# An attention and FP4 feed-forward kernel: the feed-forward chain of a group issued three pieces earlier, its input normalised a group ahead, the row maxima spread anew

## The edit

The first gate and up part goes out after the first piece of a group instead of the eighth, ahead of the turn of the negated maxima; the second and third, and what uses them on ScalarE, VectorE and GpSimd, go three pieces or one to two steps earlier. The normalised input `xf` is made on GpSimd in step 9, for two groups ahead, instead of in step 0 for the next. `SHARE` has new numbers; the sum of the work is the same.

```diff
--- before.py
+++ after.py
@@ -381,7 +381,7 @@
 
 
         UNITS = [(tb, j) for tb in range(TT) for j in range(HG)]
-        SHARE = [8, 8, 7, 6, 9, 8, 9, 4, 7, 7, 10, 7]
+        SHARE = [10, 11, 1, 4, 13, 4, 7, 3, 10, 11, 9, 5]
         EARLY = len(UNITS)
         units_of, u, spent = [], 0, 0
         total = sum(tb + 2 for tb, _ in UNITS[:EARLY])
@@ -393,7 +393,7 @@
             units_of.append(range(n0, u))
         assert u == EARLY
 
-        XV_STEP, SILU_STEP, HV_STEP = 1, 5, 6
+        XV_STEP, HV_STEP = 1, 5
 
 
         EARLY_OUT, OUT_STEP = NCH * (B - 1), 3
@@ -856,30 +856,29 @@
 
                 def after(e):
 
-                    if e == 3:
+                    if e == 0:
+                        pe.wait_ge(xqT_ready, n + 1)
                         if first:
-                            pe.wait_ge(xqT_ready, 1)
                             pe.wait_ge(mT_ready, 1)
                         else:
                             pe.wait_ge(hT_ready, FT * n)
+                        gate_up(n, 0)
+                    if e == 4:
+                        pe.wait_ge(gu_taken, 3 * n + 1)
                         turn_m(n, 1)
-                    if e == 7:
+                    if e == 8:
                         pe.wait_ge(mT_ready, 2 * n + 2)
-                        pe.wait_ge(xqT_ready, n + 1)
-                        gate_up(n, 0)
-                    if e == 11:
-                        pe.wait_ge(gu_taken, 3 * n + 1)
                         gate_up(n, 1)
-                    if e == 15:
+                    if e == 12:
                         pe.wait_ge(gu_taken, 3 * n + 2)
                         gate_up(n, 2)
-                    if e == 18 and not first:
+                    if e == 16 and not first:
                         pe.wait_ge(gu_taken, 3 * n + 3)
                         down(n - 1)
-                    if e == 22 and not first:
+                    if e == 20 and not first:
                         pe.wait_ge(x2_ready, n)
                         turn_o(2 * n - 1)
-                    if e == 25 and not final:
+                    if e == 24 and not final:
                         if first:
                             pe.wait_ge(gu_taken, 3 * n + 3)
                         else:
@@ -896,7 +895,7 @@
                     if e == 32:
                         pe.wait_ge(ot_ready, 2 * n + 1)
                         turn_h(n, 0)
-                    if e == 35:
+                    if e == 36:
                         pe.wait_ge(hT_ready, FT * n + 1)
                         turn_h(n, 1)
 
@@ -907,10 +906,7 @@
                     for p in range(PIECES[k]):
 
                         score(n, par, k, p)
-                        if k == SILU_STEP + 1:
-                            turn = units if p == MIDDLE[k] else ()
-                        else:
-                            turn = units[len(units) * p // PIECES[k]:len(units) * (p + 1) // PIECES[k]]
+                        turn = units[len(units) * p // PIECES[k]:len(units) * (p + 1) // PIECES[k]]
                         for u in turn:
                             if u == 0:
                                 pe.wait_ge(stage_in, 96 * (n + 2))
@@ -1102,15 +1098,15 @@
             def act_group(n, par, first, final):
                 def after(p):
 
-                    if p == 4:
+                    if p == 1:
+                        take_gu(n, 0)
+                    if p == 5:
                         take_m(n, 1)
                     if p == 6 and not first:
                         take_o(n - 1, 1)
-                    if p == 8:
-                        take_gu(n, 0)
-                    if p == 12:
+                    if p == 9:
                         take_gu(n, 1)
-                    if p == 16:
+                    if p == 13:
                         take_gu(n, 2)
                         act.wait_ge(gu_taken, 3 * n + 3)
                         if not first:
@@ -1118,16 +1114,16 @@
                         av(sg[:, :, :], gub[:, :, 0:I1], ACT.Tanh, scale=0.5).then_inc(tanh_ready, 1)
                     if p == 18:
                         take_o(n, 0)
-                    if p == 23 and not first:
+                    if p == 21 and not first:
                         take_ot(2 * n - 1)
-                    if p == 26 and not final:
+                    if p == 25 and not final:
                         take_xq(n + 1)
                         take_m(n + 1, 0)
                     if p == 29:
                         take_ot(2 * n)
                     if p == 33:
                         take_h(n, 0, first)
-                    if p == 36:
+                    if p == 37:
                         take_h(n, 1, first)
 
                 for k, (c, s) in enumerate(STEPS):
@@ -1326,17 +1322,17 @@
                         nc.gpsimd.affine_select(out=pr, in_=pr, pattern=[[0, HG // nm], [1, P]],
                                                 compare_op=ALU.is_ge, fill=0.0, base=0,
                                                 channel_multiplier=-1).then_inc(masked, 1)
-                    if k == 0 and not final:
-                        norm_x(n + 1)
+                    if k == 9 and n + 2 < NG:
+                        norm_x(n + 2)
                     if k == 3 and not final:
                         end_x(n + 1)
                         if not (isinstance(n, int) and n < NST - 1):
                             pool.wait_ge(pv_done, NS * (n + 2 - NST))
                         load_v(n + 1, (par + 1) % NST)
-                    if k == 6:
+                    if k == 4:
                         gate_times_up(n)
-                        if not final:
-                            split_m(n + 1, 0)
+                    if k == 6 and not final:
+                        split_m(n + 1, 0)
                     if k == 7:
                         end_h(n)
                 if not final:
@@ -1344,6 +1340,7 @@
 
             norm_x(0)
             end_x(0)
+            norm_x(1)
             split_m(0, 0)
             pool.wait_ge(parts_out, 1 + 96 * NCH * B)
             fill_stacks((2,), 2)
@@ -1684,7 +1681,7 @@
             def dve_group(n, par, first, final):
                 ix = ih = 0
                 for k in range(NS):
-                    if k == 6 and not first:
+                    if k == 5 and not first:
                         add_ffn(n - 1)
                     if k == 8 and not first:
                         norm_o(n - 1, 1)
```

## The computation

```python
xn = _layernorm(x, axis=-1)                       # second layer
x = x + _L1_attn_ref(xn, ...) + _L1_ffn_ref(xn, ...)

def _L1_attn_ref(x, norm_scale, Wq, Wk, Wv, Wo):
    ...
    scores = jnp.einsum('bthd,bshd->bhts', q, k) / jnp.sqrt(jnp.float32(dh))
    scores = scores + causal[None, None, :, :]
    weights = jax.nn.softmax(scores, axis=-1)
    out = jnp.einsum('bhts,bshd->bthd', weights, v).reshape(b, seq, d)
    return out @ Wo

def _L1_ffn_ref(x, w_gate, w_up, w_down):         # fp4_linear rounds both operands
    gate = fp4_linear(x, w_gate)
    y = fp4_linear(x, w_up)
    h = jax.nn.silu(gate) * y
    return fp4_linear(h, w_down)                  # 128 -> 352 -> 128
```

## Where the time went without the edit

| | us |
|---|---|
| time, median of 3 runs | 966.99 (966.9 to 968.37) |
| the profiled execution | 968.67, its span 967.0 |
| PE busy | 779.0 (81%) |
| DVE busy | 740.8 (77%) |
| ACT busy | 494.0 (51%) |
| POOL busy | 451.4 (47%) |

### Its profile

One profiled execution on the slowest core, in us unless ns is written; L12 is line 12 of the kernel. 1 busy time (PEld: TensorE's weight loads), 2 busy tenths in 40 slices (PEclk: granted clock), 3 DMA queues, 4 the chain that ended last, 5 costly groups with the idle time before them and its releaser, 6 DMA issues.

```text
span 967.0 us, 14531 instructions
## 1 busy us (share of the span) xinstructions
PE 779.0 (81%) x4843; PEld 379.4 (39%) x4843; DVE 740.8 (77%) x1748; ACT 494.0 (51%) x996; POOL 451.4 (47%) x677
## 2 busy tenths in 40 slices
PE   2649758778752898898898988889889889898897
PEld 1437445465530233333333433333333333343354
DVE  5785887969553977888878888788788887887834
ACT  1323424233210266666666656666666667566663
POOL 5422282543627445454534454444445454445422
PEclk9889979989875599999999999999999999999999
DMA  6000010020122402012021120220201202200002
GB/s 206 22 1 1 1 48 19 9 58 0 50 49 65 66 2 34 10 26 35 2 34 18 17 35 2 34 34 2 34 16 20 35 1 35 32 4 2 2 23 66
DMA packets 26905, 27.79 MB, mean 29 GB/s; under 512 B 3024, under 2 KB 20304, under 8 KB 26704
## 3 DMA queue, kind: packets, MB, share of 16 engines
q1 hardware_dynamic: 26832, 26.87, 13.9%
HBM read 18.08 MB, written 8.39 MB: 27 GB/s over the span
## 4 chain that ended last, share of the span: by engine, by line
DVE 36%; PE 32%; POOL 17%; issue 11%; ACT 4%; POOLq 0%; DVEq 0%; ACTq 0%
DVE PA L1613 13%; PE PC L779 6%; PE PB L754 6%; PE PA L743 5%; ACT area L1139 3%; PE PD L803 3%; POOL area L1274 2%; POOL area L1312 2%; POOL area L1311 2%; PE PA L624 2%; POOL area L1296 2%; POOL area L1315 2%; DVE area L1375 2%; DVE area L1381 2%; PE PA L586 2%
## 5 line engine op out<-in xcount | busy, mean ns | idle before, releaser
L1139 ACT ACTIVATE area<-PB 128x512 f32<-128x512 f32 (+1 forms) x608 | 330.9, 572 | 220.0 <-PE PB L754 216.0
L1613 DVE CUSTOM_DVE_ANT_0 PA<-PA,strip 128x896 f32<-128x896 f32 (+7 forms) x512 | 377.4, 781 | 74.6 <-PE PA L743 74.2
L743 PE MATMUL PA<-area 96*128 96x512 bf16 (+3 forms) x768 | 207.5, 340 | 57.3 <-DVE area L1613 51.2
L754 PE MATMUL PB<-area 99*128 99x512 bf16 (+3 forms) x768 | 214.3, 334 | 8.9 <-ACT area L1139 5.4
L1326 POOL TENSOR_SCALAR_AFFINE_SELECT area<-area 128x256 f32<-128x256 f32 (+1 forms) x224 | 99.8, 449 | 259.1 <-ACT area L1139 257.7
L779 PE MATMUL PC<-area 128*32 128x512 f32 (+3 forms) x1536 | 164.5, 501 | 0.3 <-POOL area L1326 0.3
L754 PEld LDWEIGHTS PB<-area 99*128 99x128 bf16 x768 | 65.7, 97 | 183.3 <-ACT area L1139 126.2
L743 PEld LDWEIGHTS PA<-area 96*128 96x128 bf16 x768 | 71.4, 99 | 132.9 <-DVE area L1613 94.3
L560 PE MATMUL PC<-ident,area 128*128 128x128 f32 x128 | 22.8, 307 | 70.0 <-DVE area L1511 40.2
L1613 DVE DVE_READ_ACCUMULATOR2_ANT area<- 128x1 f32 x512 | 72.2, 141 | 0.0
L1188 POOL TENSOR_TENSOR area<-area 128x1024 f32<-128x1024 f32 x8 | 20.0, 2503 | 80.5 <-ACT area L985 80.5
(11 more groups left out here) (150 smaller groups left out, 1204.2 us busy)
## 6 DMA issues: line engine op xcount, KB each, us to landing
qparts<-area SPq DMA_DIRECT2D x24, 128.0 KB, 2.4
kparts<-area SPq DMA_DIRECT2D x24, 128.0 KB, 2.4
area<-qparts SPq DMA_DIRECT2D x16, 192.0 KB
area<-kparts SPq DMA_DIRECT2D x16, 192.0 KB
x_all<-in SPq DMA_DIRECT2D x4, 512.0 KB, 4.1
area<-qparts SPq DMA_DIRECT2D x16, 128.0 KB
area<-kparts SPq DMA_DIRECT2D x16, 128.0 KB
out<-area SPq DMA_DIRECT2D x8, 256.0 KB, 2.3
```

Source lines behind the costliest of these rows:

```text
L743: last = mm(PA[:, max_bank(u) + s0 // 512, 0:sw], qst[par][0:KA, j, tb * P:(tb + 1) * P], kst[par][0:KA, j, s0:s0 + sw], start=True, stop= ...
L754: last = mm(PB[:, (BEFORE[k] + p) % 2, h * w:(h + 1) * w], kst[par][0:KM, HP[k] * p + h, s * P:(s + 1) * P], qst[par][0:KM, HP[k] * p + h, ...
L1139: av(probs[:, k % SLOTS, hp * p:hp * (p + 1), off:W], PB[:, (BEFORE[k] + p) % 2, 0:hp * w].rearrange("p (h t) -> p h t", h=hp), ACT.Exp).t ...
L1613: v.tensor_tensor_reduce(scores, scores, strip[:, T - w:T], 1.0, -3.4e38, ALU.add, ALU.max, mx[:, tb // CT, tb % CT, j:j + 1]).then_inc(ma ...
```

## Expected

No engine is full; a loop through the hidden layer sets the 38.93 us group. Savings of 1.0 + 1.2 = 2.2 us, counted as 1.5 us over 15 groups, take off 22 us: 945 us, range 928 to 962.

## On the chip

Run time went down by 1.6%.

| | before | after |
|---|---|---|
| time, median | 967.68 us (966.9 to 968.68) | 951.84 us (950.26 to 953.78) |
| ratio, 95% interval | 1 | 0.9837 (0.981 to 0.9863) |
| span of the profiled execution | 967.0 us | 951.6 us |

The kernel became 15.8 us faster, against a forecast of 22 us. Lines after the change have other numbers: L1139 (exponentials) is now L1135, L1613 (row maxima) L1610, L1623 (scaling of the attention output) L1620, L1666 (adding the down product) L1663, L1311 (first step of the hidden layer's end) L1307, L1274 (normalised input) L1270. L743, L754, L779, L803, L814 and L822 stay.

What follows compares the result with a forecast made beforehand.

Steps and rivals of the forecast that it cites:

- The wait for the hidden layer: TensorE's turn waits 1.4 us a group for the hidden layer; the earlier chain saves 1.0 us, then GpSimd's own order binds.
- The input normalised a group ahead: Normalising one group ahead adds no work and removes VectorE's 1.2 us stall a group, on the loop's first part.
- The new spread: Row maxima over the steps: moves waits about, one reason to count 1.5 us a group instead of 2.2 us.
- the way to a slower kernel: Bunched maxima make VectorE and TensorE wait 0.6 us more a group than the stalls give back; about 976 us; slower 0.11.
- The first gate and up part at the group's head: On TensorE it follows the previous group's last copy at once; a reason, without its own size, for counting 1.5 us.
- the reserve of 0.7 us: Taken off the 2.2 us a group for the first product's new place and the waits moved by the spread, leaving 1.5 us.

## Looking back

### Why the direction and range held, and where the sum failed

**The main cause.** The kernel became 15.8 us faster because the feed-forward chain now starts earlier in each of the 16 groups and the row maxima (32 units a group, each one block of 128 rows of one head, spread over 12 steps) are spread to suit it; neither does it without the other. The chain and the new spread, without the input normalised ahead, took 952.32 us, ratio 0.9818, the whole of the gain. The chain alone made the kernel slower (986.07 us, ratio 1.0171), the spread alone too (977.39 us, ratio 1.0067). What went is idle time of TensorE, 1.40 us a group: its wait for the hidden layer (1.37 us) is gone and its waits for VectorE's row maxima fell from 2.05 to 0.49 us, while its waits for ScalarE rose from 0.3 to 1.5 us. A table of the period of one group, in us, where TensorE's clock stays up:

| | old spread | new spread |
|---|---|---|
| old chain | 38.93 (the kernel before) | 38.32 |
| old chain, input ahead | 38.32 | 38.33 |
| early chain | 40.07 | 37.90 |
| early chain, input ahead | 39.56 | 37.90 (the whole change) |

The two kernels with the new spread and the old chain take longer as a whole than their 38.3 us say. In each of their groups TensorE stops for 2.05 us, and behind such stops its granted clock fell to the lower level, so that only 2 of 14 periods were at full clock throughout; one low group lasted 41.02 us, and the means of the 14 were 39.59 us (the spread alone) and 39.43 us (with the input ahead). So beside the new spread the early chain is worth 0.42 us a group at full clock, and 1.69 us on average (39.59 against 37.90 us): the rest is that the clock no longer fell. With both, TensorE has no such stop, and the clock stayed at 1.00 in every period.

**The wait for the hidden layer: right as a wait, not as a price.** The prediction said that the turn of the hidden layer (its transpose on TensorE) waits 1.4 us for GpSimd in every group, that an earlier chain can save only about 1.0 us of it because GpSimd's own order binds beyond that, and that this is a loop. With the chain alone the wait did fall by that, from 1.37 to 0.33 us, but the period grew by 1.14 us. In the whole change the wait is gone, and GpSimd starts the end of the hidden layer right behind the second mask of its step (mask at 664.85 us, the end's first instruction at 665.38). The chain that ended last then runs mainly through TensorE (59% of it, against 32%), whose idle time fell from 4.17 to 2.77 us a group. TensorE's waits for the row maxima, which fell by more than the turn's wait, were no term of the sum.

**The input normalised a group ahead: the failed term of the sum.** The prediction added 1.2 us a group for VectorE's stall, as a wait on the loop's first part. In the whole change it is worth nothing: with the normalisation put back into step 0 VectorE stood 0.91 us for it again, and the period was 37.90 us either way (952.32 us, ratio 0.9818, against 951.84 us, ratio 0.9837). Alone in the kernel before it was worth 0.61 us a group (961.31 us, ratio 0.9912). By the table the spread decides it: with the old spread the input is worth 0.61 us under the old chain and 0.51 us under the early one, with the new spread nothing under either. So with the new spread the stall does not lie on the path that sets the period. Why, the runs do not show; it is not that VectorE got more time to spare, as it was idle 6.75 us a group before (38.93 - 32.18) and 7.09 us after (37.90 - 30.81). Two waits were priced at their length and added.

**The new spread: taken for a risk, and it was the condition.** The prediction had it only as a reason to take 0.7 us off the sum, and as the way to a slower kernel (maxima bunched so that VectorE and TensorE wait for each other, about 976 us). The spread alone did come out slower, 977.39 us, with TensorE standing 2.05 us for VectorE, but by the fall of the clock, which the prediction did not have. With the old spread put back into the changed kernel the time was 981.87 us, ratio 1.0141, 1.66 us a group more. Two places hold nearly all of that. One is the group's end: from the turn to the next group's first gate and up part TensorE took 6.24 us instead of 5.16, 1.08 us more. The other is VectorE's stall of 2.98 us for the down product: with the addition of the down product moved back from step 5 to step 6 the stall was gone and the period fell by 0.55 us. TensorE's wait of 1.30 us for ScalarE was still there then and cost next to nothing: outside the group's end, that kernel's period was as long as the changed one's (32.76 against 32.74 us). Five units instead of three in step 4 and one in step 5 shortened both waits and gave 0.46 us, which overlaps with the 0.55 us.

**The first gate and up part at the group's head: seen, not priced.** The prediction said that it now follows the last copy of the group before at once. What it follows is the last step's units: TensorE works in order, waits 0.51 us for VectorE before the second unit of that step, and issues the gate and up part only then. With one unit moved from step 10 to step 11 in the changed kernel the part starts 6.20 us after the turn instead of 5.16, and the period is longer by the same 1.04 us (964.96 us, ratio 0.9964). That the part's new place makes a late end of the group dearer is not shown: with the old chain, which had it at the eighth piece, the new spread took 0.9 us off the same stretch (11.99 to 11.10 us at full clock).

**The sum.** 1.0 + 1.2 us, less 0.7 us for what was not known, made 1.5 us a group and 22 us. Measured were 1.03 us a group, 15.8 us. The prediction's range and direction held, but the composition did not: one term gave 0 where 1.2 us were counted, and the reserve of 0.7 us covered a part that decides the sign. That 1.03 us is close to the 1.0 us counted for the hidden layer is luck, since the chain alone, with that much of the wait gone, lost time.

**What stays open.** What VectorE's 1.37 us less of busy time are worth was not tried by itself. Whether the 1.9 us that VectorE stands for the down product after the change cost anything there was not tried either; that the run without this stall had as long a rest of the group (32.76 against 32.74 us) speaks against it, but it had the old spread. How often a stop of TensorE must come, or how long, before the clock falls stays open too.

### What to carry to other kernels

Where engines in order form a loop, price each wait by what would bind next if it went, and not by its length: the same stall of VectorE of about 1 us was worth 0.61 us a group with one spread and nothing with another, and a wait of TensorE of 1.30 us cost next to nothing. When work moves to the head of a stage, look at what stands at the tail of the stage before on the same engine, since one unit of 32 there was worth 1.04 us a group, as much as the whole change. Filler work is part of the schedule of the chain that it fills, so a change of the chain and a new spread have to be judged together; each alone was slower here. Look at the granted clock of every period as well: one kernel had the shorter period at full clock (38.32 against 38.93 us) and was slower, as the clock did not hold.

### What the runs showed of the hardware

A VectorE instruction of 128x128 elements that reads two operands from SBUF took 0.29 us by itself and 1.71 us where a GpSimd product of 128x704 ran beside it (1.67 us, started 0.12 us earlier). The Trainium skill, page "SBUF — State Buffer", section "Who interferes with whom", says that VectorE with two SBUF inputs and a GpSimd instruction that reads SBUF exclude each other for the length of the one that came first; the trace agrees. In the changed kernel the two lie apart in time, and VectorE was busy 1.37 us less a group with the same instructions; the instruction that is held up shows as a longer busy time in the profile, and not as a wait.

In the kernel with the new spread and the input ahead, TensorE's granted clock fell from 1.00 to 0.50, that is to 1.2 GHz, behind a stop of 2.06 us, in a stretch of 4 us of which it was busy 1.85. It did so in some groups and not in others. In the kernel with the spread alone a stop of 2.05 us came in each of 14 groups, and the turn of the hidden layer behind it took 1.06 us in 8 of them and 0.60 us in the other 6. There the stretch from 562 to 566 us shows the same 1.86 of 4 us busy, and the clock stayed at 1.00:

```profile
562.00:566.00 4.00, 1.86 (x12) 0.56 (x14) 3.97 (x6) 1.76 (x4) 3.51 (x3) 1.00 0.00 0
566.00:570.00 4.00, 3.94 (x30) 1.44 (x22) 3.93 (x10) 1.86 (x4) 1.99 (x3) 1.00 0.00 0
```

The Trainium skill, page "TensorE: Matmul & The Clock Gate", section "What's actually happening", ties this clock to how busy the engine has recently been; that the fall followed a stop agrees. The changed kernel's longest wait of TensorE for another engine in a group from 632 to 671 us is 0.71 us, and the rows of its periods show 1.00.
